# A transformer block with routed experts: VectorE's order of weight copies and value biases, and where the shared chunks stand

**Profiler page.** How to read it: one execution, slowest core, us unless ns; L and a number is a source line. 1 busy time by engine, 2 the same in 40 slices (tenths; PEclk the granted TensorE clock), 3 DMA queues, 4 the chain that set the end, 5 groups by cost and what they waited for, 6 DMA issues and landing times.

```text
span 474.2 us, 13455 instructions
## 1 busy us (share of the span) xinstructions
PE 461.1 (97%) x4525; PEld 393.7 (83%) x4526; DVE 251.8 (53%) x710; ACT 179.6 (38%) x466; POOL 202.4 (43%) x274
## 2 busy tenths in 40 slices
PE   8999999999999999999999989999999999998997
PEld 6988888888888888787677879999999999954786
DVE  1567775766668665564456833333333333345294
ACT  1213433343343344457544423443344433332121
POOL 3233666655666554655677711222333223312100
PEclk9999999999999999999999999999999999999999
DMA  8904322332232242103922431222222222210394
GB/s 261 324 16 100 100 76 53 85 113 84 62 113 77 66 116 78 29 26 148 373 107 104 173 103 58 69 79 68 67 67 68 80 77 67 67 47 24 105 345 171
DMA packets 43872, 50.35 MB, mean 106 GB/s; under 512 B 13200, under 2 KB 38960, under 8 KB 43568
## 3 DMA queue, kind: packets, MB, share of 16 engines
q1 hardware_dynamic: 38384, 38.80, 27.0%
q0 software_dynamic: 3648, 10.11, 6.2%
q10 hardware_dynamic: 1792, 0.79, 0.6%
HBM read 31.28 MB, written 13.68 MB: 95 GB/s over the span
## 4 chain that ended last, share of the span: by engine, by line
PE 90%; DVE 3%; issue 3%; SPq 2%; DMA 1%; ACT 1%; POOL 0%; DVEq 0%
PE low L1092 14%; PE high L1103 13%; PE bank L667 8%; PE low L816 8%; PE high L723 7%; PE low L769 6%; PE bank L1016 4%; PE high L780 4%; PE low L747 3%; PE low L809 3%; PE bank L697 3%; PE bank L816 3%; PE low L797 2%; PE bank L1082 2%; PE high L1134 2%
## 5 line engine op out<-in xcount | busy, mean ns | idle before, releaser
L1986 POOL DMA_INDIRECT away<-routed,etok x40 | 45.5, 1137 | 124.7 <-DVE routed L1777 106.8
L1092 PEld LDWEIGHTS low<-routed,arena 128*128 128x128 f32 x576 | 69.7, 192 | 1.8
L1092 PE MATMUL low<-routed,arena 128*128 128x128 f32 x576 | 69.9, 275 | 0.0
L1103 PE MATMUL high<-arena,routed 128*128 x288 | 68.1, 379 | 0.0
L1103 PEld LDWEIGHTS high<-arena,routed 128*128 128x128 f32 x288 | 51.9, 190 | 5.6
L1342 ACT ACTIVATE routed<-low,be1c 128x128 f32<-128x128 f32 x144 | 41.2, 368 | 16.9 <-issue 15.3
L1777 DVE TENSOR_TENSOR routed<-high,arena 128x256 f32<-128x256 f32 x36 | 15.3, 424 | 59.9 <-PE high L1103 59.9
L1191 ACT COPY arena<-high 72x432 f32<-72x432 f32 (+1 forms) x44 | 20.0, 505 | 70.9 <-PE high L780 70.9
L1915 POOL TENSOR_TENSOR arena<-arena,smax 108x576 f32<-108x576 f32 (+1 forms) x22 | 26.6, 1209 | 36.7 <-DVE smax L1408 36.6
L667 PE MATMUL bank<-arena,tokw 128*128 128x256 f32 x168 | 41.9, 382 | 0.1
L1978 POOL DMA_INDIRECT slots<-routed,slot_u x36 | 34.9, 969 | 13.4 <-issue 9.8
(11 more groups left out here) (211 smaller groups left out, 817.6 us busy)
## 6 DMA issues: line engine op xcount, KB each, us to landing
routed<-slots SPq DMA_DIRECT2D x36, 132.0 KB, 2.1
we<-in_we SPq DMA_DIRECT2D x8, 512.0 KB, 3.9
arena<-in_we SPq DMA_DIRECT2D x1, 4096.0 KB, 13.3
v_two<-arena SPq DMA_DIRECT2D x96, 36.0 KB
we<-away SPq DMA_DIRECT2D x9, 256.0 KB, 5.6
arena<-away SPq DMA_DIRECT2D x9, 256.0 KB, 6.5
out_acc<-resid SPq DMA_DIRECT2D x8, 256.0 KB, 5.9
slots<-pad SPq DMA_DIRECT2D x8, 132.0 KB, 2.4
```

What stands on the lines that cost most here:

```text
L1092: last = mm(bank[2 + G.par][:, c * P:(c + 1) * P], up_w[G.par][:, k, c * P:(c + 1) * P], xe_t[G.par][:, k, :], start=k == 0, stop=k == CD - 1)
L1103: last = mm(bank[6 + G.par][:, 0:D], ehid_t[G.par][:, c, :], we2[:, ds(e * (CH * D) + c * D, D)], start=c == 0, stop=c == CH - 1)
L1986: G_.indirect_dma_start(out=away, out_offset=bass.IndirectOffsetOnAxis(ap=etok[G.r][:, 0:1], axis=0), in_=eout[G.r][:, :], in_offset=None) ...
```

**Starting point.**

- time, median of 3 (lowest to highest): 475.94 us (475.31 to 476.63)
- the profiled execution: its time, its span: 476.1 us, 474.2 us
- TensorE matmul busy: 461.1 us (97%)
- VectorE, ScalarE, GpSimd busy: 251.8, 179.6, 202.4 us
- chain that ended last, TensorE's share: 90%
- granted TensorE clock: 1.0 in the profiled execution

**Task.**

```python
h = tok(x)                        # 16x16 patches: silu(patches @ W1 + b1) @ W2 + b2
h = h + attn(layernorm(h))        # 16 heads of 16, causal window inside the 36 tokens of an image
xf = layernorm(h)
logits = gelu(xf @ gw1 + gb1) @ gw2 + gb2           # 8 experts
topk_w, topk_idx = top_k(softmax(logits), 2)
gates = zeros.at[rows, topk_idx].set(topk_w)
out = gelu(xf @ Ws1 + bs1) @ Ws2 + bs2              # the shared expert: every token
for e in range(8):
    out = out + gates[:, e:e+1] * (gelu(xf @ We1[e] + be1[e]) @ We2[e] + be2[e])
h = h + out
```

**Change tried.** Three things. In `step_d` of VectorE the copy of a mixed tile's down weights (`dve_down_w`) is issued ahead of the tile's indices and biases and of the output addition of the tile before, where it was behind them. In attention step s, `dve_values` is issued ahead of `dve_residual` of late steps. `EARLY` goes from 4 to 5: five shared chunks in front of the expert tiles, four behind; half the output product of chunk 5 now stands ahead of the last down product, where half the hidden product of that chunk stood, and VectorE's additions at the end are ordered anew, with each wait for a shared chunk ahead of its expert additions.

```diff
@@ -71,7 +71,7 @@
 C_N = C_VALID + 1
 PAIRS = GROUPS // 2
 WIDE = 2 * NG
-EARLY = 4
+EARLY = 5
 BLOCK = 32
 Q_AT = NG - SEQ
 
@@ -1011,14 +1011,18 @@
                 pe.wait_ge(S["shgelu_done"], j + 1)
                 wait(pe, S["acc_ready"], j - 1)
                 for i in range(2):
-                    for c in range(CH):
-                        b = out_bank(j) if j < CK - 1 else 5 - i
-                        last = mm(bank[b][:, i * D:(i + 1) * D], gh[1 - j % 2][:, c, i * P:(i + 1) * P],
-                                  ws2[:, c, :], start=c == 0, stop=c == CH - 1)
-                    if j == CK - 1 and i == 0:
-                        last.then_inc(S["so_half"], 1)
-                        pe.wait_ge(S["acc_ready"], j)
-                last.then_inc(S["so_done"], 1)
+                    shared_rows(j, i)
+
+            def shared_rows(j, i):
+                for c in range(CH):
+                    b = out_bank(j) if j < CK - 1 else 5 - i
+                    last = mm(bank[b][:, i * D:(i + 1) * D], gh[1 - j % 2][:, c, i * P:(i + 1) * P],
+                              ws2[:, c, :], start=c == 0, stop=c == CH - 1)
+                if j == CK - 1 and i == 0:
+                    last.then_inc(S["so_half"], 1)
+                    pe.wait_ge(S["acc_ready"], j)
+                if i == 1:
+                    last.then_inc(S["so_done"], 1)
 
             def route_small(i):
 
@@ -1074,9 +1078,9 @@
                 u4 = G.r
                 wait(pe, S["xet_ready"], G.g - 1)
                 if G.is_number(0):
+                    pe.wait_ge(S["acc_ready"], EARLY - 2)
+                if G.is_number(1):
                     pe.wait_ge(S["acc_ready"], EARLY - 1)
-                if G.is_number(1):
-                    pe.wait_ge(S["acc_ready"], EARLY - 2)
                 pe.wait_ge(S[f"xe{u4}_in"], 16 * rows_loaded(G))
                 for c in range(CD):
                     last = nc.tensor.transpose(bank[5 - G.par][:, c * P:(c + 1) * P], xe[u4][:, c * P:(c + 1) * P],
@@ -1145,7 +1149,8 @@
                     rows_t(at(0))
                 if at(2).exists:
                     if at(2).is_number(TILES - 1):
-                        shared_hidden(EARLY + 1, 0)
+                        pe.wait_ge(S["acc_ready"], EARLY - 1)
+                        shared_rows(EARLY, 0)
                     if is_mixed(at(2)):
                         down_mixed(at(2))
                     else:
@@ -1164,9 +1169,12 @@
 
             for i in range(EARLY, CK):
                 if i + 1 < CK:
-                    for half in range(i == EARLY, 2):
+                    for half in range(2):
                         shared_hidden(i + 1, half)
-                shared_out(i)
+                if i == EARLY:
+                    shared_rows(i, 1)
+                else:
+                    shared_out(i)
 
 
         @block.scalar
@@ -1490,10 +1498,10 @@
                 dve_sums(s)
                 if ends(last):
                     dve_pre(*last[0:2])
+                if s in VALUES_AT:
+                    dve_values(VALUES_AT[s])
                 if s in PROJECT_IN and s >= LATE:
                     dve_residual(PROJECT_IN[s])
-                if s in VALUES_AT:
-                    dve_values(VALUES_AT[s])
                 if s % 2 and s // 2 + 1 < PAIRS:
                     dve_queries(s // 2 + 1)
                 if s in PROJECT_IN and s < LATE:
@@ -1826,6 +1834,7 @@
                         dve_up_w(at(0))
                 if at(1).exists:
                     if is_mixed(at(1)):
+                        dve_down_w(at(1))
                         dve_meta_mixed(at(1))
                     else:
                         dve_meta(at(1))
@@ -1835,7 +1844,6 @@
                     else:
                         dve_ey(at(2))
                 if at(1).exists and is_mixed(at(1)):
-                    dve_down_w(at(1))
                     dve_mixed(at(1))
 
             dve.wait_ge(S["tabled"], 1)
@@ -1860,26 +1868,21 @@
                                                   scalar=gate[:, 1, t:t + 1], in1=r, op0=ALU.mult, op1=ALU.add)
                 last.then_inc(S["combined"], 1)
 
-            def add_shared(j, parts):
-
-                dve.wait_ge(S["combined"], parts)
-                dve_shared(j)
-
-            combine(0)
-            combine(1)
-            dve_shared(4)
-            combine(2)
-            combine(3)
-            dve.wait_ge(S["acc_ready"], 5)
-            combine(4)
-            combine(5)
-            add_shared(5, 6)
-            combine(6)
-            combine(7)
-            combine(8)
-            add_shared(6, 7)
-            add_shared(7, 8)
-            add_shared(8, 9)
+            def combine_all(chunks):
+                for i in chunks:
+                    if i < CK - 1:
+                        dve.wait_ge(S["acc_ready"], i + 1)
+                    combine(i)
+
+
+            dve_shared(5)
+            combine_all((0, 1, 2))
+            dve_shared(6)
+            combine_all((3, 4, 5))
+            dve_shared(7)
+            combine_all((6, 7, 8))
+            dve.wait_ge(S["combined"], CK)
+            dve_shared(8)
 
 
         @block.gpsimd
```

**After the run.** Change in run time: -0.37%.

The kernel takes 474.66 us (median of 13 runs, 474.41 to 475.11), the kernel before in the same comparison 476.48 us (475.31 to 478.3). The ratio is 0.9963, with a 95% interval of 0.995 to 0.9975: 1.8 us faster. The profiled execution took 475.11 us, the highest of the 13, with a span of 473.2 us; its first scores start 0.6 us later than before (27.0 against 26.4 us), at the head of the program, where the change does nothing.

What follows compares the result with a forecast made beforehand. TensorE was taken to bound up to the last shared chunk, then VectorE the end. TensorE gains 5.0 us (2.7, 1.6, 0.7); the later read-back lets 2.8 us arrive: 473.1 us, range 471.9 to 475.0.

Steps and rivals of the forecast that it cites:

- VectorE's two new orders: Mixed expert tiles and late attention steps: earlier weight copies gain TensorE 2.7 us, value biases ahead of the residual 0.7 us.
- The fifth chunk in front: Ahead of the expert tiles: TensorE's 1.6 us wait for first rows goes entirely; the added chunk is 3.45 + 3.45 us.
- The tail: First expert addition to VectorE's end: 14.4 us pairs, 0.7 data wait, 2.0 shared additions, 0.8 last halves; ends at 469.3.
- The mixed tiles: Four mixed products waiting 3.5 us for gelu: about 0.8 us goes at each long wait, all of each short: 2.7 us.
- the copies fall in VectorE's idle time before its output addition: Mixed tiles: two weight copies of 0.43 us, issued a step-part earlier, no longer delay the sum before the gelu.
- The attention steps: Scores wait 1.3 us in two late steps; value biases first gain 0.7 us, as scores still need the residual sum.
- The sum: Last expert product 1.9 us later than before; VectorE ends at 469.3 us instead of 472.05, so 2.8 us arrive.

**Why the prediction was right, and where one of its terms was wrong.**

The prediction said 473.1 us, from a TensorE that gains 5.0 us and a VectorE that becomes the end and lets 2.8 us through. Measured were 474.66 us, 1.8 us below before (476.48). Of the 1.6 us between forecast and measurement, 0.5 us is the kernel before itself, which the forecast had started from at 475.94 us; the gain is 1.0 us short.

**The main cause of the measured gain is VectorE's two new orders**: the copies of a mixed tile's down weights ahead of the output addition, and the value biases ahead of the residual addition. With these two orders alone in the kernel before, and nothing else of the change, the time was 473.96 us against 476.25: 2.3 us, ratio 0.9946 (0.9928 to 0.9964). The last expert product ended at 439.92 us instead of 442.04, and TensorE still set the end. The prediction gave this part 3.4 us of TensorE time, at the right two places, and 2.1 us of it came. How it splits is read from the trace, not run apart: in that kernel the up product of the first mixed tile starts 0.8 us earlier than before (the attention steps, and what two traces differ by), and from there to the last expert product it takes 1.3 us less (the mixed tiles).

**The fifth chunk in front: wait gone, time not.** The prediction counted TensorE's 1.6 us wait for the first rows as gained, and took off what the later read-back costs. Both are as it said. With this part alone in the kernel (five shared chunks in front and four behind, and the new order of the last additions), the wait was gone, the last expert product came 5.2 us later, VectorE ended at 472.66 us instead of 472.05, and the kernel took 476.88 us against 476.25 (ratio 1.0011, 1.0 to 1.0021). So this part brings nothing by itself, and the two parts add up: 2.3 us gained and 0.6 us lost make 1.7 us, where the whole change gained 1.8 us. What the prediction did not draw from its own terms (3.4 us without the fifth chunk in front, 2.8 us with it) is that the two orders would do better without it. The runs point that way, 473.96 us (473.57 to 474.24) against 474.66 us (474.41 to 475.11) for the whole change, but they are two comparisons: the ranges of the times do not meet, the intervals of the ratios do.

**The tail: right in sum, by two misses that cancel.** From the first expert addition to VectorE's last the prediction counted 17.9 us; the trace after has 470.88 - 453.10 = 17.8 us. That there is hardly a wait for TensorE left in it is the mechanism that was forecast; that the sum agrees to 0.1 us is luck. It holds 1.16 us of wait for the second chunk's data instead of 0.7, and 0.1 us for TensorE instead of the about 0.7 that the 2.0 us for two shared additions left for it. The Trainium skill ("SBUF — State Buffer", the section on the DMA setup-cost knee) gives about 2 us per transfer that do not depend on its size, plus bytes / 436 GB/s; for the first pair of 256 KB, with the fixed part counted once, that is an estimate of 3.2 us. The trace has 3.8 us from the first issue at 449.31 to the first addition, somewhat more, with the next transfers already behind it.

**The mixed tiles: the term that was mis-sized.** The prediction said of TensorE's four waits for the mixed tiles' down products: "about 0.8 us goes at each long wait and all of each short one: 2.7 us". It came out as 1.3 us. From the first mixed up product to the last down product the kernel before took 25.5 us (416.57 to 442.04), the new one 24.2 us (421.27 to 445.42). The step that failed is "the copies fall in VectorE's idle time before its output addition". In the kernel before that idle time was 1.3 to 2.2 us at the first three mixed tiles:

```profile
425.81 0.86 DVE L1817 TENSOR_TENSOR routed<-high,arena 64x256 f32<-64x256 f32 x2 [1.29 <-PE high L1134]
...
436.82 0.86 DVE L1817 TENSOR_TENSOR routed<-high,arena 64x256 f32<-64x256 f32 x2 [2.16 <-PE high L1134]
```

It was not free. VectorE's sequencer reads two expert numbers from the table there, about 0.6 us each (ahead of the first of these additions from 424.32 to 425.52 us), and such reads are not counted as busy. The copies that were moved bring a read of their own along. In the changed kernel the first two of these additions are not held up by the product any more. Their wait is put down to "issue", and in the first case the sequencer is at its two reads from 429.37 to 430.57 us:

```profile
430.82 0.86 DVE L1825 TENSOR_TENSOR routed<-high,arena 64x256 f32<-64x256 f32 x2 [1.25 <-issue]
...
436.46 0.86 DVE L1825 TENSOR_TENSOR routed<-high,arena 64x256 f32<-64x256 f32 x2 [1.24 <-issue]
```

With the copies and their read in front as well, VectorE reached the output addition 1.05 and 1.25 us after the product was done, where it had come 0.2 and 0.4 us after it, and the addition, the sum, the gelu and the next product form a ring, so the lateness came back as TensorE's wait: 0.67 and 1.2 us at the two middle products, against 0.62 and 1.23 before. Only the first and the last of the four gained. With each expert number read once (8 reads instead of 24) and the copies left where they are, the addition came 0.17 us after its product, the four waits fell to 0.5 us, and the kernel took 472.83 us.

**The attention steps: a little more than said.** Predicted were 0.7 us for the value biases issued ahead of the residual addition, about 1.0 us came: in the profiles the waits of the scores (L769) fell from 1.3 to 0.3 us (0.2 with a releaser and 0.1 in the chain). The biases now end before the residual's first instruction, and the scores go on after that one instead of after the residual's three and the bias.

**The sum.** The last expert product was forecast at 443.9 us and came at 445.4: 1.4 us from the mixed tiles and 0.6 us from the profiled execution's late start, less 0.5 us gained in the stages between. VectorE ended at 470.88 us where 469.3 was forecast: 1.6 us later, 0.6 us by the late start, and the 1.0 us that the gain lacks. The time stayed near the forecast because the structure was right: the end moves from TensorE to VectorE, and from then on the end hangs on the last expert product. From that product's end to VectorE's last addition there are 25.5 us in the changed kernel (445.42 to 470.88), with the chunks alone moved (447.20 to 472.66) and with the expert numbers read once (442.83 to 468.28).

**What to carry to other kernels.**

Before an instruction is moved into an engine's idle time, look at what its sequencer does there: reads of indices into registers are not counted as busy, and here two of them filled 1.2 us of what looked like 1.3 to 2.2 us of idle time. Reading an index once for each half tile and keeping it was worth as much as the whole change, 1.8 us. Filler work moved ahead of a stage took a wait away there (1.6 us) but delayed everything behind it by the rest of its own length (5.2 us); follow the stage's last result to whatever consumes it before counting the wait as gained.

**What the runs showed of the hardware that was not expected.**

A read of one number from SBUF into a VectorE register takes 0.58 to 0.59 us of the sequencer in the two reads on the changed kernel's chain (a load of 0.30 us, an operation on registers of 0.19 us, a check of 0.02 us and short steps between them), more than a copy of 128x512 numbers, 0.42 us. In all three kernels with five chunks in front, SyncE's seventh read-back issue took longer than the others, 1.38, 1.25 and 1.35 us against 0.47 us, and the second chunk's data kept VectorE waiting 1.16, 1.08 and 1.17 us; with four chunks in front none of the first nine issues took over 0.48 us, and the wait was 0.67 and 0.42 us. The second chunk's data come with the third and fourth issue, ahead of the slow seventh, so that one alone does not explain the wait. Why both differ is open: the runs do not tell it. The longer wait is 0.4 to 0.8 us where VectorE sets the end.
